# First attention: value matmuls of four key steps issued as one batch, with twelve probability buffers

### Which function is being tuned?

```python
def _L0_attn_a_ref(x, W_q, W_k, W_v, W_o):
    ...
    q = _rope(proj(W_q))
    k = _rope(proj(W_k))
    v = proj(W_v)
    scores = jnp.einsum('bhsd,bhtd->bhst', q, k) * ATTN_SCALE
    causal = jnp.triu(jnp.ones((s, s), dtype=bool), k=1)
    scores = jnp.where(causal, -jnp.inf, scores)
    probs = jax.nn.softmax(scores, axis=-1)
    out = jnp.einsum('bhst,bhtd->bhsd', probs, v)
    out = out.transpose(0, 2, 1, 3).reshape(b, s, e)
    return out @ W_o

x = x + _L0_attn_a_ref(_layernorm(x, axis=-1), L0_attn_a_W_q, ...)   # x is (2, 1024, 128)
x = x + _L0_ffn_ref(...)
x = x + _L0_attn_b_ref(...)
x = x + _L0_ffn_ref(...)
```

### What does the change do?

The values of four key steps are issued back to back: after the scores of step n = 4, 8, 12, ... come the values of n - 4 to n - 1, and the last four come at the end. Twelve half steps of probabilities have buffers (48 KB of each partition, 24 KB before). The tiles `qkh` and `qkl`, from which the queries and keys are stored to HBM, are allocated in the scope of the stage before, so that the buffers can lie where they were; ScalarE and VectorE therefore wait for the stores (`qk_st`) ahead of their loops. The bank stream runs four banks further ahead. What each matmul computes, and its tile shape, are as before.

```diff
 LAG = 1
-NPB = 6
+PB = 4
+NPB = 12
 TB = 3
...
-        due = min(len(flow), each + 8 + (t + 1) * each // STEPS)
+        due = min(len(flow), each + 12 + (t + 1) * each // STEPS)
...
-        qkh = sb("qkh", [P, 2, N], f32r)
-        qkl = sb("qkl", [P, 2, N], f32r)
...
             layernorm_transposed(nc, "ln1", X, xh, xl, ident, PS, prepare)
 
+            qkh = sb("qkh", [P, 2, N], f32r)
+            qkl = sb("qkl", [P, 2, N], f32r)
...
                         scores(t)
                         for x in by_step[t]:
                             bank(x)
-                    if n >= LAG:
-                        values(n - LAG)
-                for n in range(TOTAL // 2 - LAG, TOTAL // 2):
+                    if n >= PB and (n - LAG) % PB == PB - 1:
+                        for v in range(n - LAG - PB + 1, n - LAG + 1):
+                            values(v)
+                for n in range(TOTAL // 2 - PB, TOTAL // 2):
                     values(n)
...
+                act.wait_ge(qk_st[0], 96)
+                act.wait_ge(qk_st[1], 96)
                 for t in range(TOTAL):
...
                 dve.wait_ge(filled, 15)
+                dve.wait_ge(qk_st[0], 96)
+                dve.wait_ge(qk_st[1], 96)
                 for t in range(-1, TOTAL + 1):
```

### What did one profiled run look like?

One profiled execution on the slowest core, in us unless ns is written; L12 is line 12 of the kernel. 1 busy time (PEld: TensorE's weight loads), 2 busy tenths in 40 slices (PEclk: granted clock), 3 DMA queues, 4 the chain that ended last, 5 costly groups with the idle time before them and its releaser, 6 DMA issues. The chain is left out here.

```text
span 1739.8 us, 27085 instructions
## 1 busy us (share of the span) xinstructions
PE 1579.1 (91%) x8690; PEld 1217.9 (70%) x8690; DVE 1370.6 (79%) x2212; ACT 978.9 (56%) x1690; POOL 514.7 (30%) x484
## 2 busy tenths in 40 slices
PE   5499999996889966899999999999999999877997
PEld 3354445442768845688888888888888888755886
DVE  6476656653669971799999999999999999776896
ACT  2024544545445534677777777777777777534553
POOL 5101111113234523432233333223333322023453
PEclk9557867868889988899999999999999999978999
DMA  3400000000035526233333222333322233003733
GB/s 123 158 1 19 19 19 19 19 0 20 10 73 85 90 103 239 62 75 74 83 84 84 56 60 65 72 84 84 84 55 60 66 72 85 0 28 59 80 82 63
DMA packets 80619, 113.82 MB, mean 65 GB/s; under 512 B 6449, under 2 KB 58673, under 8 KB 80434
## 3 DMA queue, kind: packets, MB, share of 16 engines
q1 hardware_dynamic: 79698, 109.93, 28.6%
q10 hardware_dynamic: 864, 3.15, 0.5%
HBM read 46.86 MB, written 15.86 MB: 36 GB/s over the span
## 5 line engine op out<-in xcount | busy, mean ns | idle before, releaser
L242 ACT ACTIVATE ab_PTh<-PS 128x512 fp32r<-128x512 f32 x512 | 278.6, 596 | 212.8 <-PE PS L196 212.8
L248 DVE TENSOR_TENSOR ab_PTl<-PS,ab_PTh 128x512 fp32r<-128x512 f32 x512 | 329.3, 685 | 30.2 <-ACT ab_PTh L242 19.8
L222 DVE TENSOR_REDUCE ab_nmax<-PS 128x1 f32<-128x1024 f32 x256 | 311.0, 1215 | 31.2 <-PE PS L184 31.2
L228 ACT ACTIVATE ab_probs<-PS,ab_nmax 128x1024 f32<-128x1024 f32 x256 | 287.2, 1122 | 2.6 <-DVE ab_nmax L222 2.6
L669 DVE TENSOR_REDUCE pa_NMP<-PS 128x4 f32<-128x512 f32 x288 | 183.7, 686 | 124.6 <-PE PS L548 124.2
L196 PE MATMUL PS<-ident,ab_probs 128*128 128x128 f32 x2048 | 266.6, 273 | 0.1
L638 ACT ACTIVATE ca_PT<-PS 128x1024 f32<-128x1024 f32 (+1 forms) x192 | 147.5, 813 | 197.5 <-PE PS L583 197.3
L196 PEld LDWEIGHTS PS<-ident,ab_probs 128*128 128x128 f32 x2048 | 237.6, 141 | 28.0 <-issue 1.1
L182 PE MATMUL PS<-ab_K,ab_QS 128*128 128x512 f32 x512 | 223.9, 437 | 13.7 <-PEq L1135 12.9
L184 PE MATMUL PS<-ab_K,ab_QS 128*128 128x512 f32 x512 | 202.4, 395 | 0.0
L213 PE MATMUL PS<-ab_PTl,ab_V 128*128 128x512 f32 x512 | 201.8, 394 | 0.0
(11 more groups left out here) (187 smaller groups left out, 2728.3 us busy)
## 6 DMA issues: line engine op xcount, KB each, us to landing
e_cw<-cw SPq DMA_DIRECT2D x16, 1024.0 KB, 15.9
ab_K<-ab_rh SPq DMA_DIRECT2D x64, 256.0 KB, 5.1
ab_K<-ab_T SPq DMA_DIRECT2D x64, 256.0 KB, 5.1
ab_QS<-ab_rh SPq DMA_DIRECT2D x32, 256.0 KB, 2.9
ab_QS<-ab_T SPq DMA_DIRECT2D x32, 256.0 KB, 3.7
ab_VS<-v_b SPq DMA_DIRECT2D x16, 512.0 KB, 3.9
e_raw<-in_f_w SPq DMA_DIRECT2D x20, 384.0 KB, 16.0
v_b<-ab_probs SPq DMA_DIRECT2D x8, 512.0 KB, 2.7
```

The source lines that it names most:

```text
L222: nc.vector.tensor_reduce(nmax[:, k % 4:k % 4 + 1], src, AX.X, ALU.max, negate=True).then_inc(A.max_ready, 1)
L228: nc.scalar.activation(prob[k % 2][:, 0:w], flat(bank(k))[:, 0:w], ACT.Exp, bias=nmax[:, k % 4:k % 4 + 1], scale=1.0, **kw).then_inc(A.p_r ...
L242: nc.scalar.activation(part(k, PTh, a, b), src(m, a, b), ACT.Copy).then_inc(A.ph_ready, 1)
L248: nc.vector.tensor_tensor(part(k, PTl, a, b), src(m, a, b), part(k, PTh, a, b), ALU.subtract).then_inc(A.pl_ready, 1)
```

### How fast was the old version?

| | |
|---|---|
| median of 3 runs | 1749.61 us (1729.99 to 1756.12) |
| profiled execution | 1741.51 us, span 1739.8 us |
| TensorE busy | 1579.1 us, 91% |
| VectorE busy | 1370.6 us, 79% |
| ScalarE busy | 978.9 us, 56% |
| GpSimd busy | 514.7 us, 30% |
| mean granted TensorE clock | 0.905 |
| first attention, score and value loop | about 100 to 405 us of the span |

### What was expected?

TensorE time was taken to bound the first attention. Savings of 14 to 21 us, less 4 us of waits and 1 us for stores, gave near -13 us and a forecast of 1735 us, range 1695 to 1768 us.

### What happened to the run time?

Slower: a run takes 3.4% more time than it did.

The kernel after takes 1798.95 us (median of 4 runs, 1796.14 to 1802.71) against 1745.19 us for the kernel before (4 runs): a ratio of 1.0339, with a 95% interval of 1.0263 to 1.0416. It is slower, and the 1735 us and the range that were predicted missed it.

A forecast was written before the change was run, and what follows sets the result against it.

The forecast's parts named there:

- TensorE sets the pace in this loop: First attention, about 90 to 410 us: TensorE busy 36 of every 38 us, so only its time counts.
- a removed entry into the column tiles is worth 0.19 us, 14 us in all, 21 with the entry side: First attention's value steps: 72 entries into the column-tiled form go, saving 14 us, or 21 if entry costs 0.1 us more.
- some 4 us come back as waits behind the batches: Behind each batch, scores and banks are packed closer, so TensorE waits at full clock; 4 us of the saving is lost.
- the clock may go either way, 30 to 40 us for 0.1: First attention: clock unknown, 0.87 and 0.60 in neighbouring stretches; a mean 0.1 higher or lower moves it 30 to 40 us.
- the stores and the rest cost about 1 us: Before the first reduction: stores of the second batch's queries and keys must land, about 1 us, once.
- The way to the other side: First attention: waits after batches lower TensorE's load, clock sinks some 0.07, kernel 1775 us; slower by over 2% had chance 0.10.

### Why was the prediction wrong?

**The main cause.** The change made the kernel slower because TensorE was granted a lower clock in the loop of the first attention: 0.76 before, 0.67 after. Length times clock is 236 us before and 248 us after, so some 43 us of the 59 us that the loop grew by are the clock alone. (The bank stream is the side stream of matmuls from which the row maxima are taken; its lead is how many banks it runs ahead. Length times clock is called full-clock length here.) The fall has two sources, each shown alone. With the lead of the bank stream back at 8 and batches kept, the kernel took 1780.13 us (ratio 1.0208, interval 1.0157 to 1.0259), at clock 0.67: the batches cost time by themselves. With one key step at a time and the lead of 12 kept, it took 1816.46 us (1.0385), in a loop at clock 0.60 with a full-clock length of 232 us, no more than before: the lead costs by itself, through the clock. With both taken back and only the buffers, moved tiles and store waits left, it took 1742.18 us (0.9986). The two losses don't add.

**Step: TensorE sets the pace in this loop. Right.** It is idle 18.0 of 310.5 us before and 34.9 of 369.5 after. Halving the columns of VectorE's reductions in the kernel after still left a loop of 342 us, with TensorE busy for 310.8 of them.

**Step: a removed entry into the column tiles is worth 0.19 us, 14 us in all, 21 with the entry side. Near for the value matmuls, but not won by the loop.** At full clock four value steps that took 1.06 + 0.85 + 0.64 + 0.42 us take 2.36 us in a batch, 0.20 us less per entry, of which some 0.07 us had overlapped the next matmul. The Trainium skill, page TensorEngine Tiling (Array Packing), section Key Properties, says that changing the tiling mode drains TensorE; that 0.20 us fits it. With the lead at 8 in both, the value matmuls of the loop come to 78 us at full clock one step at a time and to 66 us in batches, 12 us less. But TensorE's whole busy time, times clock, is 222 us without batches and 220 us with them. The rest of its work grew by about the saving, and the prediction had no term for that; why it grew is open.

**Step: some 4 us come back as waits behind the batches. Near for the batches alone.** With the lead at 8 the batches raised TensorE's idle time in the loop from 18.4 to 24.1 us. In the whole change it grew by 17 us, from 18.0 to 34.9: the waits for ScalarE's exponentials from 2.7 to 14.0 us, the banks' waits for VectorE from 0.3 to 7.9 us, and the waits of the transposes of the maxima from 3.4 to 10.1 us, while 6.0 us of other waits for VectorE went. The 10.1 us come with the lead, which was given no price: they were 10.7 us with one key step at a time and the lead of 12, and none were left with batches and the lead of 8.

**Step: the clock may go either way, 30 to 40 us for 0.1. This is the step that failed, together with the next one.** The price was somewhat low (0.09 cost about 43 us), but the failure is the sign: I treated it as open when the change bears on it. In this loop the clock depends on the value matmuls and on how they are spread. With 8 of 12 value steps left out of the kernel before, the loop's clock fell to 0.53 and it took 319.5 us, no less than with all of them, though 67 us of full-clock length were gone. In the kernel after, mostly 7 to 19 us of other matmuls lie between batches: the clock was 0.83 to 1.00 in the 3.5 us behind each of the 24 batches, and it was back at 0.55 and 0.58 in the 11.2 and 9.0 us after that in two cases read closely, so that the next batch starts low. The value matmuls ran at a mean clock of 0.59 in batches and of 0.72 one step at a time, both with the lead at 8. The two neighbouring stretches of 0.87 and 0.60 that I quoted as "the same kind of work" did not hold the same work: from 206 to 224 us, mostly 512-wide key steps, the clock was 1.00, and from 226 to 245 us, with masked banks and mostly narrow steps, 0.50. That is no rule of the shapes, though: with one key step at a time and only the masked banks put back at the lead of 12, eight masked banks in a row ran at 1.00 and wide steps ahead of them at 0.50.

**Step left out: the lead of the bank stream. It failed by being put at nothing.** I gave the four extra banks no price at all, and alone they cost a ratio of 1.0385, more than the batches. They move the transposes of the maxima and the first two masked banks of each group into its 512-wide key steps. With one key step at a time and the lead at 12, putting the masked banks back gave 1.010 over eight runs, and putting the transposes back gave 1.009, against 1.0385 with neither. So it takes both shifts for most of the loss. That it works through the clock is shown; why the pair tips it, and not one, is not.

**Step: the stores and the rest cost about 1 us. Not contradicted.** Together with the buffers and the moved tiles they gave 0.9986, with an interval from 0.9947 to 1.0024, which is too wide to measure 1 us.

**The way to the other side** that I named, waits that pull the clock down by 0.07 to 1775 us, had the direction and nearly the size of the fall in clock (0.09), but not its cause. With a useless full-array matmul ahead of each unmasked bank TensorE was idle only 18.0 of 489.6 us, and the clock was 0.64. With one key step at a time and the transposes put back it was idle 17.6 us, less than the 18.0 of the kernel before, and the clock was 0.70 for 0.76. So the clock falls without added waits. Whether they add to the fall is not shown: halving VectorE's reductions raised the clock only from 0.67 to 0.69, but left 31.2 us idle.

The Trainium skill, page TensorE: Matmul & The Clock Gate, section Part 1: The HAM clock gate, says that the low clock is the default and that activity releases it, by how busy TensorE has been. The trace agrees in part: the two levels are there, but the profile's busy share doesn't predict them here. It is 0.94 in the loop before (292.54 of 310.5 us) at clock 0.76, and 0.93 with one step at a time at lead 12 (359.81 of 386.4 us) at clock 0.60.

### What carries over to other kernels?

Where a stage runs at a granted clock between its two levels, multiply length by clock for each stretch before you forecast, and look which work stands where it is high: a reorder that saves work can cost more in clock than it saves. Treat constants such as a prefetch lead as part of the change, since they decide which work shares a stretch. And when several edits come together, run the grid of the two largest, as their costs need not add: here 1.0208 and 1.0385 alone, 1.0339 together.

### What did the runs show of the hardware that was not expected?

- Nearly the same full-clock length took from 310 to 386 us in the loop by the order of issue: 310.5 x 0.76, 326.5 x 0.70, 334.1 x 0.69, 352.1 x 0.67 and 386.4 x 0.60 are all 229 to 236 us.
- Leaving out two thirds of the value steps saved no time in the one run (319.5 us for 310.5): the clock fell from 0.76 to 0.53.
- In the kernel after, the batches of value matmuls mostly ran at a low clock themselves (0.50 to 0.77, the last one aside), and the clock was up just behind them (0.83 to 1.00).
- A full-array matmul of 256 columns ahead of each of 224 banks did not raise the clock (0.64 for 0.67) and cost 120 us of loop (489.6 for 369.5). Which property of the value matmuls matters to the clock wasn't isolated.
